# Graph attention and expert layer on one core: the update's loads issued inside the message stage, and the last group's logits between the last two messages

## The chip, the cores and the metric

The kernel runs on one core of a Trainium2 chip. The metric is the device time of one execution in microseconds; three runs of the kernel before gave 1750.99 to 1752.94, with a median of 1751.94. The core has five engines with instruction streams of their own: TensorE (PE, its weight loads are shown as PEld), VectorE (DVE), ScalarE (ACT), GpSimd (POOL) and SyncE (SP), which in this kernel issues most of the DMAs. They are joined by semaphores.

## The reference, cut to what matters

```
x: 6250 x 512, src and dst: 100000 edges sorted by dst
n   = layernorm(x)
el  = einsum(n @ W_src + b_src, attn_l)      er = einsum(n @ W_dst + b_dst, attn_r)     # 6250 x 8 each
v   = n @ W_val + b_val
e   = leaky_relu(el[src] + er[dst], 0.2);  a = exp(e - max over dst) / (sum over dst)
x1  = x + segment_sum(v[src] * a, dst)       # 6250 x 512
n1  = layernorm(x1);  r = n1 @ Wr + br;  expert = argmax(r)  (top 1 of 8, its gate is 1)
out = x1 + relu(n1 @ W1[expert] + b1[expert]) @ W2[expert] + b2[expert]
```

## The kernel before, in words

The program has five stages, one after the other: a projection stage that writes a table of 6272 rows (512 values of v and 8 logits each) to memory, the message stage, the node update, a routing stage and the expert layer. Each stage is a block of its own: all five engines meet at a barrier at its end, and none starts the next stage's instructions before that.

**The message stage** goes over 832 steps of 128 edges, 4 steps to a group, 208 groups (g = 0 to 207). For a group GpSimd gathers the table rows of its edges (four indirect DMAs). TensorE spreads the destination's logits to the edges (`spread`). VectorE's `logits(g)` makes four small instructions on them, ScalarE's `exp` turns the result into weights, and VectorE's `messages(g)` multiplies the gathered rows by the weights (a small instruction and a large one). TensorE's `accumulate(g)` sums the messages by destination in PSUM with one-hot matrices. The one-hot products are the matmuls on `msg_hot`; the profile counts 16 to a group. Whenever a block of 128 nodes is complete, TensorE opens the next block in the other half of the PSUM (two matmuls on zeros), ScalarE copies the finished one out (`evacuate_block`) and SP stores it to `sums` (`store`). There are 49 such blocks. The buffer of messages has two slots, so `messages(g)` waits until group g - 2 has been summed.

The order on each engine is the order in which the code is written. VectorE's loop body is: messages of g, logits of g + 2, one-hot matrices of g + 6. ScalarE's is: exponent of g + 2, indices of g + 8, evacuation of the blocks that end in group g, staging of g + 4. SP runs the stores alone: each waits for its block to be copied out, then for its own transfer to land. The last pass over the groups (g = 200 to 207) is written out.

**The node update** goes over 49 tiles of 128 nodes. For a tile SP loads the summed messages (`upd_agg`) and x (`upd_xt`), VectorE inverts the denominator (`upd_den`), ScalarE scales the eight heads (`upd_rst`, eight instructions), takes a root and copies the transposed tile; VectorE adds x, takes the moments and normalises; TensorE transposes and multiplies by the router weights; SP stores the row (`x_rows`). The rings of `upd_agg` and `upd_xt` have 8 tiles, and 5 tiles are loaded ahead. Ahead of these loads SP issues the loads of the router weights and bias (`upd_wr`, `upd_brb`), and VectorE and TensorE wait for both before anything else of the stage. VectorE's first instruction thus waits for `weights_in` and for tile 0.

Of the kernel before, what the change touches and what calls it, by code (L numbers as in the profile page):

```python
# [5 lines left out]
F32 = mybir.dt.float32  # L6
# [7 lines left out]
P = 128  # L14
N = 6250
E = 100000
D = 512
# [3 lines left out]
NT = -(-N // P)  # L21
NLAST = N - (NT - 1) * P
# [5 lines left out]
NG = STEPS // G  # L28
Q = 8
U = 8  # L30
# [7 lines left out]
SUM = D + H  # L38
# [14 lines left out]
class Chain:  # L53


    def __init__(self, eng, sem):
        self.eng, self.sem, self.n, self.made = eng, sem, 0, 0
# [7 lines left out]
def wait(eng, sem, value):  # L65

    if not isinstance(value, int) or value > 0:
        eng.wait_ge(sem, value)
# [15 lines left out]
def below(count):  # L84

    return lambda t: not isinstance(t, int) or t < count


def tiles(eng, chain, count, ring, step, straight=1):


    def one_pass(k):
        before = chain.made if chain else 0
        for r in range(ring):
            if not isinstance(k, int) or ring * k + r < count:
                step(ring * k + r, r, k)
        if chain and isinstance(k, int):
            chain.per = chain.made - before

    last = count // ring - 1  # L100
    for k in range(straight):
        one_pass(k)
    looped(eng, chain, straight, last, one_pass)
    for k in range(last, -(-count // ring)):
        one_pass(k)
# [7 lines left out]
def tensors(nc, ctx, tag):  # L113
    sb = lambda name, shape, dt=F32: ctx.enter_context(nc.sbuf_tensor(f"{tag}_{name}", shape, dt))
    ps = lambda name, shape, dt=F32: ctx.enter_context(nc.psum_tensor(f"{tag}_ps_{name}", shape, dt))
    sem = lambda name: ctx.enter_context(nc.semaphore(f"{tag}_{name}"))
    return sb, ps, sem
# [377 lines left out]
            tiles(pe, None, NT, 4, step, PIECES)  # L495


def message_phase(nc, c, table, dst_rows, sums):


    with ExitStack() as ctx:
        sb, ps, sem = tensors(nc, ctx, "msg")
# [45 lines left out]
        exists = below(NG)  # L548
# [9 lines left out]
        @block.sync  # L558
        def _(sp):
            sp.sem_inc(out_free, 2)  # L560

            def store(b, s, turn):
                sp.wait_ge(block_read, b + 2)
                sp.dma_start(sums[bass.ds(b * P, P), :], out[:, s * SUM:(s + 1) * SUM]).then_inc(block_out[s], 16)
                sp.wait_ge(block_out[s], 16 * (turn + 1))
                sp.sem_inc(out_free, 1)

            with sp.Fori(0, NT // 2) as k:
                for s in range(2):
                    store(2 * k + s, s, k)  # L570
            store(NT - 1, 0, NT // 2)

        @block.gpsimd
# [38 lines left out]
        def _(dve):  # L612
            link = Chain(dve, ordered)

            def turned_hots(g, q, turn):

                dve.wait_ge(dst_in[q // WG % 2], 16 * (turn + 1))
                dve.tensor_scalar(hotT[:, q % S].rearrange("p g n -> p (g n)"), dst_wide[:, q // WG % 2, q % WG],
                                  c.part[:, 0:1], None, ALU.is_equal).then_inc(hotT_ready, 1)

            def hots(g, q):

                wait(dve, summed, g - Q + 1)
                for j in range(G):
                    ins = dve.tensor_scalar(hot[:, q, j], c.lane[:, :], c.step_dst[:, bass.ds(g * G + j, 1)], None, ALU.is_equal)  # L625
                ins.then_inc(hot_ready, 1)

            def logits(g, q, turn):

                dve.wait_ge(er_ready, g + 1)  # L630
                dve.wait_ge(gathered[q], 16 * G * (turn + 1))
                wait(dve, weights_ready, g - S + 1)
                b = q % S
                link(dve.tensor_tensor(z[:, b], rows[:, q, :, D:ROW], ps_er[b][:, :, H:], ALU.add))  # L634
                link(dve.scalar_tensor_tensor(z[:, b], z[:, b], NEG_SLOPE, z[:, b], ALU.mult, ALU.max))
                link(dve.tensor_tensor(z[:, b], z[:, b], ps_er[b][:, :, 0:H], ALU.subtract))
                dve.tensor_scalar(z2[:, b], z[:, b], 0.0, None, ALU.min).then_inc(logits_ready, 1)  # L637

            def messages(g, q, b):
                dve.wait_ge(weights_ready, g + 1)  # L640
                wait(dve, summed, g - 1)
                dve.tensor_scalar(message[:, b, :, D:SUM], weight[q % S], 1.0, None, ALU.mult)
                dve.tensor_tensor(message[:, b, :, 0:D].rearrange("p g (h f) -> p g h f", h=H),  # L643
                                  rows[:, q, :, 0:D].rearrange("p g (h f) -> p g h f", h=H),
                                  weight[q % S].unsqueeze(3).broadcast_to([P, G, H, HD]), ALU.mult).then_inc(messages_ready, 1)
# [72 lines left out]
            def one_pass(k):  # L718
                for q in range(U):
                    g = U * k + q  # L720
                    messages(g, q % Q, q % 2)
                    if exists(g + 2):
                        logits(g + 2, (q + 2) % Q, U // Q * k + (q + 2) // Q)
                    if exists(g + 6):
                        turned_hots(g + 6, (q + 6) % Q, U // Q * k + (q + 6) // Q)
                        hots(g + 6, (q + 6) % Q)

            made = link.made
            one_pass(0)
            link.per = link.made - made  # L730
            looped(dve, link, 1, NPASS - 1, one_pass)
            one_pass(NPASS - 1)

        @block.scalar
# [193 lines left out]
            one_pass(NPASS - 1)  # L928


def node_update_phase(nc, c, x, sums, x1_rows, Wr, br):

    R = 8
    with ExitStack() as ctx:
        sb, ps, sem = tensors(nc, ctx, "upd")
        wr = sb("wr", [P, KC, NX])
        brb = sb("brb", [P, NX])
        agg = sb("agg", [P, R, SUM])
        xt = sb("xt", [P, R, D])
        den = sb("den", [P, 2, H])  # L940
        rst = sb("rst", [P, 2, D])
        stats = sb("stats", [P, 2, 6])
# [4 lines left out]
        ps_t = [ps(f"t{i}", [P, D]) for i in range(2)]  # L947
        ps_r = [ps(f"r{i}", [P, NX]) for i in range(2)]
        weights_in = sem("weights_in")
        tile_in = [sem(f"tile_in{i}") for i in range(R)]  # L950
        row_out = [sem(f"row_out{i}") for i in range(4)]
        den_ready, averaged = sem("den_ready"), sem("averaged")
        added, moments, std_ready, xn_ready = sem("added"), sem("moments"), sem("std_ready"), sem("xn_ready")
# [2 lines left out]
        exists = below(NT)  # L956
        block = ctx.enter_context(nc.Block())

        @block.sync
        def _(sp):  # L960
            sp.dma_start(wr[:, :, :], Wr.rearrange("(k p) n -> p k n", p=P)).then_inc(weights_in, 16)
            sp.dma_start(brb[:, :], br.rearrange("(o n) -> o n", o=1).broadcast_to([P, NX])).then_inc(weights_in, 16)

            def load(i, r):
                wait(sp, added, i - R + 1)
                n = NLAST if isinstance(i, int) and i == NT - 1 else P
                sp.dma_start(agg[:, r], sums[bass.ds(i * P, P), :]).then_inc(tile_in[r], 16)
                sp.dma_start(xt[0:n, r], x[bass.ds(i * P, n), :]).then_inc(tile_in[r], 16)

            def store(i, r):  # L970
                sp.wait_ge(xn_ready, i + 1)
                sp.dma_start(x1_rows[bass.ds(i * P, P), :], row[:, r]).then_inc(row_out[r], 16)

            def step(i, r, k):
                if exists(i + 5):
                    load(i + 5, (r + 5) % R)
                if not isinstance(i, int) or i > 0:
                    store(i - 1, (r + 3) % 4)

            for i in range(5):  # L980
                load(i, i)
            tiles(sp, None, NT, R, step)
            store(NT - 1, (NT - 1) % 4)
            for r in range(4):
                sp.wait_ge(row_out[r], 16 * -(-(NT - r) // 4))
# [475 lines left out]
        self.attn = sb("attn", [P, 2, D])  # L1461


class FfnWeights:


# [9 lines left out]
def gnn_ffn(nc, x, src, dst, W_src, b_src, W_dst, b_dst, W_val, b_val, attn_l, attn_r, Wr, br, W1, b1, W2, b2, y):  # L1476
    table = nc.dram_tensor("node_table", (NT * P, ROW), F32).ap()
    src_pad = nc.dram_tensor("src_pad", (EPAD,), I32).ap()
    dst_pad = nc.dram_tensor("dst_pad", (EPAD,), I32).ap()
    sums = nc.dram_tensor("sums", (NT * P, SUM), F32).ap()  # L1480
    x1_rows = nc.dram_tensor("x1_rows", (NT * P, XROW), F32).ap()
    dst_rows = nc.dram_tensor("dst_rows", (SCH * P * P,), BF16).ap()
    with ExitStack() as ctx:
        c = Shared(nc, ctx)
        with ExitStack() as preparation:
            w = ProjectionWeights(nc, preparation)
            prepare_phase(nc, c, w, x, table, src, dst, W_src, b_src, W_dst, b_dst, W_val, b_val, attn_l, attn_r,
                          src_pad, dst_pad, dst_rows)
        message_phase(nc, c, table, dst_rows, sums)
        node_update_phase(nc, c, x, sums, x1_rows, Wr, br)  # L1490
        f = FfnWeights(nc, ctx)
        route_phase(nc, c, f, W1, b1, W2, b2)
        ffn_phase(nc, c, f, x1_rows, y)
# [21 lines left out]
```

## Time and profile before

| | |
|---|---|
| median of three runs | 1751.94 us (1750.99 to 1752.94) |
| the profiled execution, its own time | 1752.64 us |
| its span (first to last instruction) | 1750.5 us |
| outside the span | 2.14 us |
| TensorE busy, share of the span | 1479.8 us, 85% |
| VectorE busy | 1282.4 us, 73% |
| GpSimd busy | 964.4 us, 55% |
| ScalarE busy | 531.9 us, 30% |

The page is an average over five stages with different limits. The message stage ends at about 1311 us of the span, the update at about 1459, routing at about 1493, and the expert layer fills the rest. In the page's row of 40 slices (43.8 us each) ScalarE shows 9 in the three slices of the update and 1 to 3 elsewhere, and the granted clock of TensorE (PEclk) is 5 tenths from the end of the message stage to the expert layer. Of the change only the seam between message stage and update is of interest, so the rows below are of that seam.

### The profile page before, as it was taken

How to read it: one execution, taken by the hardware profiler on the slowest of the kernel's cores; microseconds unless marked ns; L12 is line 12 of the kernel's file. 1: busy time of each engine (PE TensorE's matmuls, PEld its weight loads, DVE VectorE, ACT ScalarE, POOL GpSimd, SP SyncE). 2: the span in 40 equal slices, each digit the busy share in tenths (PEclk: the TensorE clock that was granted, in tenths of full speed). 3: DMA queues.
4: the chain of work that ended last, by engine and by line, in shares of the span. 5: the costliest groups of instructions: out<-in, count | busy, mean ns of one | idle time of the engine just before them, and what ended most of it. 6: DMA issues, size and time to landing. Idle time of an engine off the chain costs nothing. (4 is left out here: it accounts for less than half of the span.)

```text
span 1750.5 us, 40495 instructions
## 1 busy us (share of the span) xinstructions
PE 1479.8 (85%) x8584; PEld 1204.4 (69%) x8585; DVE 1282.4 (73%) x3469; ACT 531.9 (30%) x2033; POOL 964.4 (55%) x1093
## 2 busy tenths in 40 slices
PE   4999939888888888888898888988787994799996
PEld 3888827667676767766677667777666993566664
DVE  5756568878878878877888768888758998455553
ACT  1321112222222222223222323332219991122221
POOL 2300047777777777777777777777730003444442
PEclk9999969999999899999899989999995555899998
DMA  5444458878888888888888888888849987433331
GB/s 190 143 133 133 130 173 236 237 236 243 242 252 242 243 247 248 248 239 269 249 247 254 254 249 259 267 259 254 255 135 302 284 269 270 134 124 120 121 117 41
DMA packets 136685, 374.16 MB, mean 214 GB/s; under 512 B 23344, under 2 KB 27442, under 8 KB 136204
## 3 DMA queue, kind: packets, MB, share of 16 engines
q0 software_dynamic: 75968, 250.03, 48.8%
q1 hardware_dynamic: 52316, 93.79, 16.3%
q10 hardware_dynamic: 8208, 28.58, 4.9%
q14 instruction: 171, 1.40, 0.2%
q8 instruction: 22, 0.36, 0.1%
HBM read 320.29 MB, written 54.70 MB: 214 GB/s over the span
## 5 line engine op out<-in xcount | busy, mean ns | idle before, releaser
L584 POOL DMA_INDIRECT msg_rows<-node_table,msg_index x832 | 794.2, 955 | 237.8 <-issue 225.9
L855 PE MATMUL msg_ps_sum<-msg_message,msg_hot 128*128 128x260 f32 x3328 | 841.9, 408 | 28.8 <-DVE msg_message L643 23.6
L855 PEld LDWEIGHTS msg_ps_sum<-msg_message,msg_hot 128*128 128x128 f32 x3328 | 650.0, 201 | 135.7 <-issue 33.1
L643 DVE TENSOR_TENSOR msg_message<-msg_rows,msg_ps_chain 128x2048 f32<-128x2048 f32 x208 | 473.4, 2276 | 0.0
L757 ACT COPY msg_stage<-logit 128x48 bf16 x832 | 190.6, 231 | 175.0 <-issue 102.9
L840 PEld LDWEIGHTS msg_ps_chain<-msg_stage,msg_hotT 128*128 128x128 bf16 x2496 | 87.1, 96 | 174.5 <-issue 138.1
L840 PE MATMUL msg_ps_chain<-msg_stage,msg_hotT 128*128 128x16 bf16 x2496 | 93.5, 170 | 124.3 <-ACT msg_stage L757 116.0
L625 DVE TENSOR_SCALAR msg_hot<-lane,step_dst 128x128 f32<-128x128 f32 x832 | 187.3, 297 | 0.0
L455 PE MATMUL prp_ps_v<-proj,prp_xT 128*128 128x264 f32 x784 | 184.6, 389 | 0.0
L763 ACT ACTIVATE msg_ps_chain<-msg_z 128x32 f32<-128x32 f32 x208 | 41.8, 201 | 447.3 <-DVE msg_z L637 327.2
L455 PEld LDWEIGHTS prp_ps_v<-proj,prp_xT 128*128 128x128 f32 x784 | 146.7, 192 | 23.1
L634 DVE TENSOR_TENSOR msg_z<-msg_rows,msg_ps_chain 128x32 f32<-128x32 f32 x208 | 38.2, 183 | 121.4 <-issue 89.7
L1289 POOL DMA_INDIRECT out<-ffn_yo,nodes x56 | 56.7, 1013 | 119.4 <-DVE ffn_yo L1317 119.4
L1161 POOL TENSOR_SCALAR rou_place<-lane,rou_row_of 128x128 bf16<-128x128 f32 x14 | 15.6, 1133 | 183.9 <-DVE rou_row_of L1204 183.9
L1379 PE MATMUL ffn_ps_h<-w,ffn_xT 128*128 x448 | 108.2, 385 | 4.0 <-ACT ffn_xT L1349 3.4
L1394 PE MATMUL ffn_ps_y<-w,ffn_hT 128*128 x224 | 105.4, 593 | 0.6 <-ACT ffn_hT L1354 0.6
L1051 ACT ACTIVATE upd_rst<-upd_agg,upd_den 128x64 f32<-128x64 f32 x392 | 98.8, 337 | 8.8 <-DVE upd_den L998 8.8
L1316 DVE TENSOR_TENSOR ffn_yo<-ffn_ps_y,b2b 128x512 f32<-128x512 f32 x56 | 38.7, 692 | 74.4 <-PE ffn_ps_y L1394 74.4
L1379 PEld LDWEIGHTS ffn_ps_h<-w,ffn_xT 128*128 128x128 f32 x448 | 81.8, 193 | 14.6 <-issue 5.4
L1094 PEld LDWEIGHTS upd_ps_r<-upd_wr,upd_xT 128*128 128x128 f32 x392 | 89.5, 333 | 0.0
L575 POOL MEMSET msg_junk<- 1x9 f32 x1 | 0.1, 98 | 157.8 <-POOLq L125 157.8
L1094 PE MATMUL upd_ps_r<-upd_wr,upd_xT 128*128 128x8 f32 x392 | 83.9, 344 | 0.0
(188 smaller groups left out, 1310.9 us busy)
## 6 DMA issues: line engine op xcount, KB each, us to landing
msg_dst_wide<-dst_rows ACTq DMA_DIRECT2D x52, 512.0 KB
msg_rows<-node_table,msg_index POOLq DMA_INDIRECT x832, 3.9
node_table<-prp_row SPq DMA_DIRECT2D x49, 260.0 KB, 2.1
sums<-msg_out SPq DMA_DIRECT2D x49, 260.0 KB, 4.1
upd_agg<-sums SPq DMA_DIRECT2D x49, 260.0 KB, 3.7
x_rows<-upd_row SPq DMA_DIRECT2D x49, 257.0 KB, 3.9
prp_xt<-in_x SPq DMA_DIRECT2D x48, 256.0 KB, 2.8
upd_xt<-in_x SPq DMA_DIRECT2D x48, 256.0 KB, 4.5
```

What stands on the lines that cost most here:

```text
L455: ins = pe.matmul(ps_v[s][:, half, 0:PROJ // 2], xT[:, s, k * P:(k + 1) * P], w.proj[:, k, half * (PROJ // 2):(half + 1) * (PROJ // 2)], s ...
L584: pool.indirect_dma_start(out=rows[:, r, j], out_offset=None, in_=table, in_offset=bass.IndirectOffsetOnAxis(ap=index[:, r, j:j + 1], axis ...
L625: ins = dve.tensor_scalar(hot[:, q, j], c.lane[:, :], c.step_dst[:, bass.ds(g * G + j, 1)], None, ALU.is_equal)
L643: dve.tensor_tensor(message[:, b, :, 0:D].rearrange("p g (h f) -> p g h f", h=H), rows[:, q, :, 0:D].rearrange("p g (h f) -> p g h f", h=H ...
L757: ins = act.copy(stage[:, b, j].rearrange("p a l -> p (a l)"), c.logit3[:, bass.ds(at, 6 * H)])
L840: ins = pe.matmul(ps_er[e][:, j], hotT[:, e, j], stage[:, b, j, part], start=part == 0, stop=part == 2)
L855: ins = pe.matmul(ps_sum[:, half * BANK:][:, bass.ds(at, SUM // 2)], hot[:, q, j], message[:, q % 2, j, half * (SUM // 2):(half + 1) * (SU ...
L1051: ins = act.activation(rst[:, s, h * HD:(h + 1) * HD], agg[:, r, h * HD:(h + 1) * HD], ACT.Identity, scale=den[:, s, h:h + 1])
L1094: ins = pe.matmul(ps_r[s][:, :], xT[:, s, k * P:(k + 1) * P], wr[:, k], start=k == 0, stop=k == KC - 1)
L1289: pool.indirect_dma_start(out=y, out_offset=bass.IndirectOffsetOnAxis(ap=c.nodes[:, t:t + 1], axis=0), in_=yo[:, t % 2], in_offset=None, b ...
L1379: ins = pe.matmul(ps_h[:, s], xT[:, s, k * P:(k + 1) * P], f.w1[:, k, bass.ds(e * HID, HID)], start=k == 0, stop=k == KC - 1)
L1394: ins = pe.matmul(ps_y[s][:, :], hT[:, s, k * P:(k + 1) * P], f.w2[:, k, bass.ds(e * D, D)], start=k == 0, stop=k == HC - 1)
```

## The change

Three things are changed.

1. The rings `agg` and `xt` of the update and their eight semaphores are allocated ahead of the message stage and live through both stages (a new class `UpdateTiles`). They are 8 x (520 + 512) floats, 33 KB of each partition.
2. SP issues the ten loads of the first five tiles inside the message stage, after the loop of 48 stores and ahead of the 49th store. The update no longer issues them at its start.
3. In the last pass VectorE computes the logits of group 207 after the messages of group 206, no longer ahead of them.

```diff
 def message_phase(nc, c, u, table, dst_rows, sums, x):
...
             with sp.Fori(0, NT // 2) as k:
                 for s in range(2):
                     store(2 * k + s, s, k)
+            for i in range(u.ahead):
+                u.load(sp, sums, x, i, i)
             store(NT - 1, 0, NT // 2)
...
                     messages(g, q % Q, q % 2)
-                    if exists(g + 2):
+                    if isinstance(g, int) and g == NG - 2:
+                        logits(NG - 1, (NG - 1) % Q, U // Q * k + (NG - 1) % U // Q)
+                    elif isinstance(g, int) and g == NG - 3:
+                        pass
+                    elif exists(g + 2):
                         logits(g + 2, (q + 2) % Q, U // Q * k + (q + 2) // Q)
...
-            for i in range(5):
-                load(i, i)
             tiles(sp, None, NT, R, step)
...
+class UpdateTiles:
+    def __init__(self, nc, ctx):
+        sb = lambda name, shape: ctx.enter_context(nc.sbuf_tensor(name, shape, F32))
+        self.ring, self.ahead = 8, 5
+        self.agg = sb("upd_agg", [P, self.ring, SUM])
+        self.xt = sb("upd_xt", [P, self.ring, D])
+        self.tile_in = [ctx.enter_context(nc.semaphore(f"upd_tile_in{i}")) for i in range(self.ring)]
+
+    def load(self, eng, sums, x, i, r):
+        n = NLAST if isinstance(i, int) and i == NT - 1 else P
+        eng.dma_start(self.agg[:, r], sums[bass.ds(i * P, P), :]).then_inc(self.tile_in[r], 16)
+        eng.dma_start(self.xt[0:n, r], x[bass.ds(i * P, n), :]).then_inc(self.tile_in[r], 16)
```

VectorE at the end of the message stage. `msg_ps_chain1`, `2` and `3` belong to groups 205, 206 and 207; L642 and L643 are `messages`, L634 to L637 are `logits`. Before:

```order
L642 TENSOR_SCALAR msg_message<-msg_ps_chain1 128x4x8 [waits msg_summed,msg_weights_ready]
L643 TENSOR_TENSOR msg_message<-msg_rows,msg_ps_chain1 128x4x512
L634 TENSOR_TENSOR msg_z<-msg_rows,msg_ps_chain3 128x32 [waits msg_weights_ready,msg_gathered7,msg_er_ready]
L635 SCALAR_TENSOR_TENSOR msg_z<-msg_z 128x32 [waits msg_ordered]
L636 TENSOR_TENSOR msg_z<-msg_z,msg_ps_chain3 128x32 [waits msg_ordered]
L637 TENSOR_SCALAR msg_z2<-msg_z 128x32 [waits msg_ordered]
L642 TENSOR_SCALAR msg_message<-msg_ps_chain2 128x4x8 [waits msg_summed,msg_weights_ready]
L643 TENSOR_TENSOR msg_message<-msg_rows,msg_ps_chain2 128x4x512
L642 TENSOR_SCALAR msg_message<-msg_ps_chain3 128x4x8 [waits msg_summed,msg_weights_ready]
L643 TENSOR_TENSOR msg_message<-msg_rows,msg_ps_chain3 128x4x512
```

The same place on VectorE after the change:

```order
L644 TENSOR_SCALAR msg_message<-msg_ps_chain1 128x4x8 [waits msg_summed,msg_weights_ready]
L645 TENSOR_TENSOR msg_message<-msg_rows,msg_ps_chain1 128x4x512
L644 TENSOR_SCALAR msg_message<-msg_ps_chain2 128x4x8 [waits msg_summed,msg_weights_ready]
L645 TENSOR_TENSOR msg_message<-msg_rows,msg_ps_chain2 128x4x512
L636 TENSOR_TENSOR msg_z<-msg_rows,msg_ps_chain3 128x32 [waits msg_weights_ready,msg_gathered7,msg_er_ready]
L637 SCALAR_TENSOR_TENSOR msg_z<-msg_z 128x32 [waits msg_ordered]
L638 TENSOR_TENSOR msg_z<-msg_z,msg_ps_chain3 128x32 [waits msg_ordered]
L639 TENSOR_SCALAR msg_z2<-msg_z 128x32 [waits msg_ordered]
L644 TENSOR_SCALAR msg_message<-msg_ps_chain3 128x4x8 [waits msg_summed,msg_weights_ready]
L645 TENSOR_TENSOR msg_message<-msg_rows,msg_ps_chain3 128x4x512
```

The four instructions of `logits(207)` have gone past the two of `messages(206)`; the exponent of ScalarE that waits for them, and what stands behind it there, moves with them.

SP across the seam, before (the row with L568 is the end of the store loop, the L564 under it is the 49th store):

```order
L568 COMPARE_AND_BRANCH
L564 DMA sums<-msg_out 128x520 [waits msg_block_read]
L501 UNCONDITIONAL_BRANCH [waits msg_block_out0]
L959 UNCONDITIONAL_BRANCH [waits barrier_Pool_Activation_PE_DVE_SP_release]
L961 DMA upd_wr<-in_L0_ffn_Wr 128x4x8
L962 DMA upd_brb<-in_L0_ffn_br 128x8
L967 DMA upd_agg<-sums 128x520
L968 DMA upd_xt<-in_x 128x512
```

and after (two of the ten loads ahead of the store are shown; three more pairs stand above them):

```order
L1476 DMA upd_agg<-sums 128x520
L1477 DMA upd_xt<-in_x 128x512
L564 DMA sums<-msg_out 128x520 [waits msg_block_read]
L501 UNCONDITIONAL_BRANCH [waits msg_block_out0]
L963 UNCONDITIONAL_BRANCH [waits barrier_Pool_Activation_PE_DVE_SP_release]
L965 DMA upd_wr<-in_L0_ffn_Wr 128x4x8
L966 DMA upd_brb<-in_L0_ffn_br 128x8
L1476 DMA upd_agg<-sums 128x520
L1477 DMA upd_xt<-in_x 128x512
```

Ten loads now stand ahead of the last store and of the barrier; behind the weights' loads come those of tile 5 on.

## Rows read from the trace of the kernel before

**Rows 1.** Windows over the seam: busy us (xinstructions) per engine, clock, DMA, GB/s.

```profile
core 0: us, PE busy (x) PEld busy (x) DVE busy (x) ACT busy (x) POOL busy (x), PEclk, DMA share, GB/s
1292.00:1294.00 2.00, 1.97 (x20) 1.45 (x19) 1.38 (x3) 0.58 (x3) 0.00 (x0) 1.00 0.24 93
1330.00:1340.00 10.00, 9.68 (x46) 9.30 (x45) 9.51 (x31) 9.95 (x39) 0.00 (x0) 0.50 0.95 289
```

**Rows 2.** Timeline, end of the message stage: start, us, engine, what, [idle before <- releaser].

```profile
1292.99 5.52 PE L855 MATMUL msg_ps_sum<-msg_message,msg_hot 128*128 128x260 f32 x24
1294.99 0.18 DVE L634 TENSOR_TENSOR msg_z<-msg_rows,msg_ps_chain 128x32 f32<-128x32 f32 x1
1295.66 0.18 DVE L637 TENSOR_SCALAR msg_z<-msg_z 128x32 f32<-128x32 f32 x1
1295.87 0.20 ACT L763 ACTIVATE msg_ps_chain<-msg_z 128x32 f32<-128x32 f32 x1 [2.50 <-DVE msg_z L637]
1296.86 0.19 DVE L642 TENSOR_SCALAR msg_message<-msg_ps_chain 128x32 f32<-128x32 f32 x1 [1.03 <-PE msg_ps_sum L855]
1296.97 2.28 DVE L643 TENSOR_TENSOR msg_message<-msg_rows,msg_ps_chain 128x2048 f32<-128x2048 f32 x1
1298.57 8.93 PE L855 MATMUL msg_ps_sum<-msg_message,msg_hot 128*128 128x260 f32 x40
1298.95 0.59 ACT L775 COPY msg_out<-msg_ps_sum  x1 [2.88 <-PE msg_ps_sum L847]
1300.59 0.19 DVE L642 TENSOR_SCALAR msg_message<-msg_ps_chain 128x32 f32<-128x32 f32 x1 [1.34 <-PE msg_ps_sum L855]
1300.70 2.28 DVE L643 TENSOR_TENSOR msg_message<-msg_rows,msg_ps_chain 128x2048 f32<-128x2048 f32 x1
1307.33 0.39 PE L847 MATMUL msg_ps_sum<-zeros_bf 128*128 128x260 bf16 x2
1307.94 0.59 ACT L775 COPY msg_out<-msg_ps_sum  x1 [8.40 <-PE msg_ps_sum L847]
```

**Rows 3.** The store's line, 1298 to 1302 (two rows), then SP's release of its buffer.

```profile
L564 SPq DMA_DIRECT2D sums<-msg_out x1: 332/332/332, 1299.7 to 1299.7; - x1
...
DMA to landing us min/median/max: 2.3/2.3/2.3
...
L566 SPq EVENT_SEMAPHORE  x2: 17/17/17, 1302.0 to 1310.7; - x2
```

**Rows 4.** Timeline, start of the update.

```profile
1310.98 0.40 SPq L961 DMA_DIRECT2D upd_wr<-in_L_ffn_Wr  x1
1311.43 0.50 SPq L962 DMA_DIRECT2D upd_brb<-in_L_ffn_br  x1
1311.98 0.42 SPq L967 DMA_DIRECT2D upd_agg<-sums  x1
1312.92 0.43 SPq L967 DMA_DIRECT2D upd_agg<-sums  x1
1316.27 0.17 DVE L997 TENSOR_SCALAR upd_den<-upd_agg 128x8 f32<-128x8 f32 x1 [13.29 <-DMA upd_xt<-in_x]
1316.39 0.43 SPq L968 DMA_DIRECT2D upd_xt<-in_x  x1
1316.71 3.92 ACT L1051 ACTIVATE upd_rst<-upd_agg,upd_den 128x64 f32<-128x64 f32 x16 [8.18 <-DVE upd_den L998]
1316.87 0.65 SPq L967 DMA_DIRECT2D upd_agg<-sums  x1
```

**Rows 5.** DMA issues with size and us to landing, by narrow windows of issue.

```profile
upd_wr<-in_L_ffn_Wr SPq DMA_DIRECT2D x1, 16.0 KB, 1.9
upd_brb<-in_L_ffn_br SPq DMA_DIRECT2D x1, 4.0 KB, 3.3
upd_agg<-sums SPq DMA_DIRECT2D x1, 260.0 KB, 4.2
upd_xt<-in_x SPq DMA_DIRECT2D x1, 256.0 KB, 5.7
```

More of the change, by code:

```diff
@@ L495, in _, with message_phase @@
             tiles(pe, None, NT, 4, step, PIECES)
-def message_phase(nc, c, table, dst_rows, sums):
+def message_phase(nc, c, u, table, dst_rows, sums, x):
     with ExitStack() as ctx:
@@ L928, in _, with node_update_phase @@
             one_pass(NPASS - 1)
-def node_update_phase(nc, c, x, sums, x1_rows, Wr, br):
+def node_update_phase(nc, c, u, x, sums, x1_rows, Wr, br):
     R = 8
@@ L937, in node_update_phase @@
         brb = sb("brb", [P, NX])
-        agg = sb("agg", [P, R, SUM])
-        xt = sb("xt", [P, R, D])
+        agg, xt, tile_in = u.agg, u.xt, u.tile_in
         den = sb("den", [P, 2, H])
@@ L949, in node_update_phase @@
         weights_in = sem("weights_in")
-        tile_in = [sem(f"tile_in{i}") for i in range(R)]
         row_out = [sem(f"row_out{i}") for i in range(4)]
@@ L965, in load @@
                 wait(sp, added, i - R + 1)
-                n = NLAST if isinstance(i, int) and i == NT - 1 else P
-                sp.dma_start(agg[:, r], sums[bass.ds(i * P, P), :]).then_inc(tile_in[r], 16)
-                sp.dma_start(xt[0:n, r], x[bass.ds(i * P, n), :]).then_inc(tile_in[r], 16)
+                u.load(sp, sums, x, i, r)
             def store(i, r):
@@ L1488, in gnn_ffn @@
                           src_pad, dst_pad, dst_rows)
-        message_phase(nc, c, table, dst_rows, sums)
-        node_update_phase(nc, c, x, sums, x1_rows, Wr, br)
+        with ExitStack() as update:
+            u = UpdateTiles(nc, update)
+            message_phase(nc, c, u, table, dst_rows, sums, x)
+            node_update_phase(nc, c, u, x, sums, x1_rows, Wr, br)
         f = FfnWeights(nc, ctx)
```

## The prediction

> **What bounds the kernel now.** The page's averages say little about a seam between two stages, so I read windows over the seam first, then the timeline across it, then the landing times of the DMAs on it.
>
> The windows [rows 1] show two regimes. From 1292 us TensorE is busy at a granted clock of 1.00 (2.4 GHz), while GpSimd has finished its gathers and the DMA engines go quiet (a share of 0.24): the tail of the message stage is TensorE working off what is left. In the update ScalarE is busy 9.95 us of 10, TensorE 9.68 at a clock of 0.50 (1.2 GHz) and the DMA engines 0.95 of their time: ScalarE bounds it, and two others stand close behind.
>
> The timeline [rows 2] gives the tail. TensorE sums without a gap: 24 matmuls from 1292.99 in 5.52 us, then 40 from 1298.57 in 8.93 us, then the opening of a block that ends at 1307.72. That is four groups (204 to 207), 0.223 to 0.230 us to a matmul. VectorE waits for TensorE ahead of both last messages (1.03 and 1.34 us). So VectorE does not set the end of this stage.
>
> The update begins [rows 4] with SP's first issue at 1310.98, and its real start is VectorE's first `upd_den` at 1316.27, 5.29 us later, released by the landing of tile 0. From ScalarE's first `upd_rst` at 1316.71 the stage runs on its bounding engine, so what matters is how far this first instruction moves. A later gap does not help: the 16 instructions of tiles 0 and 1 take 3.92 us in one piece.
>
> **The change part by part.**
>
> *Rings allocated earlier.* No instruction is added. The buffers of the message stage lie 33 KB further on in each partition. I take 0; no row prices it, and the only bound that I can give is the spread of the three runs, 1 us either way.
>
> *Logits of group 207 behind the messages of 206.* Ahead of the messages of 206 stood four instructions from 1294.99 to 1295.84, 0.85 us. They are followed by 1.03 us of waiting for TensorE [rows 2], so taking them away starts nothing earlier: gain 0. Then the messages of 206 end at 1299.25 and the logits run to about 1300.0 (1294.99 lay 0.09 before the end of the large instruction ahead of it, so 1299.16 + 0.85). The exponent takes 1300.04 to 1300.24. The messages of 207 began at 1300.59, held by TensorE, so they still begin there: 0.3 us to spare. If they came late, TensorE would want them only after 24 of its 40 matmuls, 1298.57 + 24 x 0.223 = 1303.9, and they end at 1302.98: 0.9 us more. Cost 0; bounds from -0.85 (all four instructions worth something) to +1 (that the cover is a microsecond short).
>
> *What stands behind the exponent on ScalarE.* This is the hidden part of that edit. The exponent of 207 is ahead of the evacuation of block 47 there. It ran at 1295.87, and the evacuation ran at 1298.95 when TensorE had closed the block. Now the exponent ends at 1300.24, and the evacuation follows some branches later; I take 1300.6 to 1301.2 instead of 1298.95 to 1299.54, 1.65 us later. TensorE needs it at 1307.3, so there it is covered. But SP's store of this block goes from 1299.7 to 1301.4, and it lands 2.3 us after issue [rows 3] at 1303.7. SP waits for that before it leaves the loop.
>
> *Ten loads ahead of the last store.* SP leaves the loop at about 1303.9 (1302.0 to 1302.2 without the late exponent). Ten issues took 1316.87 - 1311.98 = 4.9 us in the update [rows 4], so SP comes to the last store at 1308.8; before, it was issued at 1308.6, when the last block had been copied [rows 2]. The issue alone costs 0.2 us. The transfers cost more. In the update the third load was issued at 1312.92 and took 4.2 us, the tenth at 1316.39 and took 5.7 us [rows 4, 5]: they landed at 1317.1 and 1322.1, so a load of 256 to 260 KB passes each 5.0/7 = 0.71 us. Issued from 1303.9, with the first landing after 2.3 us like a single store, the tenth lands at 1303.9 + 2.3 + 9 x 0.71 = 1312.6. The last store has its 260 KB behind that, on the same queue: 1313.3. Before, SP released its buffer at 1310.7 [rows 3]. The barrier goes 0.3 us after that, so SP's first issue of the update is at 1313.6 instead of 1310.98: +2.6 us.
>
> The Trainium skill bears on this step, in the page "DMA: Bandwidth & Descriptors", section "Queues, rings and completion order": on each DMA engine the descriptors of one issuing engine's ring are consumed in ring order. The landing times [rows 5], each later by 0.71 us although issued every 0.49, agree with it. It speaks against the placing of these loads: by it the store can't pass them, which gives the +2.6 us; without it the store would land 2.1 us after its issue as before, and the barrier would move by 0.2.
>
> *The start of the update.* The weights' loads come first as before. The bias was issued 0.45 us after SP's start and landed after 3.3 us [rows 5], 3.75 us after SP's start; `upd_den` of tile 0 waited 5.29, for the tile. With the tile there, VectorE waits for the bias alone and starts after 3.8 us: -1.5 us. So most of the start gap stays, since the small loads are not moved. The bounds are 0.45 + 1.9 = 2.35 us (the bias as quick as the router weights), which gives -2.9, and 5.29 (the bias no quicker than the tile), which gives 0.
>
> The same page of the Trainium skill, section "Rules for kernel authors", has the rule that speaks for the change: issue a DMA early, compute, and wait late, and its fixed cost is hidden. The trace would allow 5.29 us for it if every load of the start were early; two of them are not, which leaves the 1.5 us.
>
> *The rest of the update.* Tiles 1 to 4 are there from the start, and tile 5 is issued 0.9 us after the barrier. ScalarE ran without a gap after 1316.71 anyway, so nothing more comes of it. The end of the update, the routing and the expert layer shift as a whole.
>
> **The sum.** Logits 0, barrier +2.6, start of the update -1.5: +1.1 us. On the profiled execution's own time, 1752.64 us (span 1750.5 and 2.14 around it), that is 1753.7. This execution lies 0.70 above the median of the three runs, so for the median I forecast 1751.94 + 1.1 = 1753.0 us: no change that can be told, since a difference of 0.2%, 3.5 us, is about what a measurement of this kernel can tell from none.
>
> **The rivals.**
>
> *The last store does not wait for the loads.* If a write to memory passes reads into the core, or the loads are spread so that the store's part gets through early, the barrier moves by 0.2 us and the start gains 1.5: -1.3 us, 1750.6. For it: no row shows a store behind a burst of loads. Against it: the steady growth of the landing times.
>
> *The loads start early or the bias lands fast.* If ScalarE's evacuation isn't held by the exponent, the loads go out at 1302.2, the store lands at 1302.2 + 2.3 + 10 x 0.71 = 1311.6, the barrier moves by 0.9 and the sum is -0.6 us. If the bias takes 1.9 us, it is 2.6 - 2.9 = -0.3 us. Both: -2.0. That is 1750 to 1751.6. For the second: `upd_wr`, ahead of the bias, landed after 1.9 us. Against the first: the exponent stands ahead of the evacuation in ScalarE's stream, and its input exists only at 1300.
>
> *The burst holds the barrier up (slower).* The mechanism is the same queue, its price the time that one load takes. In the update a tile moves 260 + 256 + 257 KB in 2.70 us, 0.90 us to a transfer, at a DMA share of 0.95 [rows 1]. At 0.90 in place of 0.71 the eleven transfers take 1.9 us more and the sum is +3.0 us. At 0.95 it passes 3.5 us and is a slowdown that can be told; at 1.0, or with the loads out a microsecond later, it is about +4, 1756. Against it: outside the steady state nothing but these loads is on the queues, and at 0.71 us they ran under the same conditions.
>
> *The messages' tail or something further on moves.* Group 207 late by up to 1 us, the logits worth 0.85, the clock of TensorE rising at another moment in the expert layer, or the buffers' new places: a few microseconds of either sign, on no row of the seam.
>
> *The change does not do what it says.* The ten loads do stand ahead of the store in SP's order. What can fail is that they bring anything, and that is the forecast.
>
> **How the numbers follow.** Forecast 0.50; store free of the loads 0.17; early loads or fast bias 0.15; slower through the burst 0.09; something elsewhere 0.09. The first three lie within 0.2% of 1751.94 (1748.4 to 1755.4) nearly always. Faster by over 0.2% needs more than all gains together (-2.9 from the bias with the barrier unmoved is -2.7), so it has part of the last case, 0.05. Slower has most of the burst rival and a third of the last, 0.10. Within 0.2%: 0.85. The range runs from 1749.6, the store rival less a microsecond for the spread of the medians, to 1756.0, the burst rival.
>
> **What would show each step.** In the profile after: `logits(207)` ending near 1300.0 and the messages of 207 starting near 1300.6 with TensorE as the releaser, its 40 matmuls still without a gap; the evacuation of block 47 near 1300.6; ten load issues from about 1303.9; the last store's landing near 1313.3, 4.5 us after issue instead of 2.1; SP's first issue of the update near 1313.6; `upd_den` 3.8 us later at 1317.4, released by `upd_brb`. The forecast is wrong if the last store lands within 2.5 us of its issue, if `upd_den` waits for less than 3 or more than 5 us after SP's start, or if the update or a later stage takes more than a microsecond more or less than before.

## The result

The changed kernel is slower. Its median is 1755.55 us over 16 runs (1751.98 to 1760.02), against 1751.82 us over 16 runs of the kernel before; the ratio is 1.0023, with a 95% interval of 1.0016 to 1.0030. The forecast was 1753.0 us in a range of 1749.6 to 1756.0: the time lies in the range, but the likeliest case, no change that can be told, is not what came. A second comparison of the same two kernels gave 1755.26 against 1752.48 us, a ratio of 1.0014 (1.0005 to 1.0023). The profiled execution took 1754.19 us with a span of 1752.4; before it was 1752.64 and 1750.5.

| | before | after |
|---|---|---|
| profiled execution, span | 1752.64, 1750.5 us | 1754.19, 1752.4 us |
| PE, DVE, POOL, ACT busy | 1479.8, 1282.4, 964.4, 531.9 | 1483.3, 1284.0, 965.6, 531.8 |
| last block opening on TensorE starts | 1307.33 | 1307.70 |
| SP's first issue of the update | 1310.98 | 1315.50 |
| first `upd_den` on VectorE | 1316.27 | 1319.03 |
| first `upd_rst` on ScalarE | 1316.71 | 1319.47 |

The busy times tell nothing here; the seam does. From the start of the last block opening to the first `upd_rst` it is 9.38 us before and 11.77 us after: 2.4 us more. This length, which I call the seam from here on, is the measure for all kernels below: in their profiles the last block opening began anywhere from 1304.8 to 1311.2 us, so that times from the span's start carry up to a few microseconds that have nothing to do with the seam.

The timeline of the changed kernel over the seam (start, us, engine and line, what, idle before and its releaser), which answers to [rows 2] and [rows 4]:

```profile
1297.23 0.19 DVE L644 TENSOR_SCALAR msg_message<-msg_ps_chain 128x32 f32<-128x32 f32 x1 [1.78 <-PE msg_ps_sum L861]
1298.93 8.93 PE L861 MATMUL msg_ps_sum<-msg_message,msg_hot 128*128 128x260 f32 x40
1299.53 0.18 DVE L636 TENSOR_TENSOR msg_z<-msg_rows,msg_ps_chain 128x32 f32<-128x32 f32 x1
1300.41 0.20 ACT L769 ACTIVATE msg_ps_chain<-msg_z 128x32 f32<-128x32 f32 x1 [6.66 <-DVE msg_z L639]
1300.96 0.19 DVE L644 TENSOR_SCALAR msg_message<-msg_ps_chain 128x32 f32<-128x32 f32 x1 [0.59 <-PE msg_ps_sum L861]
1301.28 0.59 ACT L781 COPY msg_out<-msg_ps_sum  x1 [0.67 <-issue]
1304.56 0.34 SPq L1476 DMA_DIRECT2D upd_agg<-sums  x1
...
1307.70 0.39 PE L853 MATMUL msg_ps_sum<-zeros_bf 128*128 128x260 bf16 x2
...
1308.74 0.43 SPq L1477 DMA_DIRECT2D upd_xt<-in_x  x1
1309.22 0.43 SPq L564 DMA_DIRECT2D sums<-msg_out  x1
1315.50 0.38 SPq L965 DMA_DIRECT2D upd_wr<-in_L_ffn_Wr  x1
1315.92 0.50 SPq L966 DMA_DIRECT2D upd_brb<-in_L_ffn_br  x1
...
1319.03 0.17 DVE L997 TENSOR_SCALAR upd_den<-upd_agg 128x8 f32<-128x8 f32 x1 [15.69 <-DMA upd_brb<-in_L_ffn_br]
...
1319.47 3.93 ACT L1051 ACTIVATE upd_rst<-upd_agg,upd_den 128x64 f32<-128x64 f32 x16 [10.57 <-DVE upd_den L998]
```

The events come in the order that the prediction gave: the messages of 207 still wait for TensorE (0.59 us), the 40 matmuls stand in one piece of 8.93 us as before, and ScalarE's copy of block 47 now comes behind the exponent with 0.67 us of its own issue. SP then issues ten loads and the last store. What is longer than forecast is the hole between 1309.22 and 1315.50. The landing times say what fills it. Issues of the changed kernel with size and us to landing: the third load, the last store, the bias.

```profile
upd_agg<-sums SPq DMA_DIRECT2D x1, 260.0 KB, 3.6
sums<-msg_out SPq DMA_DIRECT2D x1, 260.0 KB, 5.9
upd_brb<-in_L_ffn_br SPq DMA_DIRECT2D x1, 4.0 KB, 3.1
```

The last store landed 5.9 us after its issue, at 1315.1; the store of block 47 in the kernel before took 2.3 [rows 3]. The windows of the changed kernel (busy us and instructions by engine, clock, DMA share, GB/s) show no engine of the core computing after 1309 us. The DMA engines are full until 1314 (a share of 0.92 to 1.06 in each microsecond from 1307 on), not always at the same rate, and nearly idle for the last microsecond before the landing:

```profile
1307.00:1308.00 1.00, 1.00 (x6) 0.59 (x5) 0.00 (x0) 0.00 (x0) 0.00 (x0) 1.00 1.05 353
...
1311.00:1312.00 1.00, 0.00 (x0) 0.00 (x0) 0.00 (x0) 0.00 (x0) 0.00 (x0) 0.73 0.92 298
...
1313.00:1314.00 1.00, 0.00 (x0) 0.00 (x0) 0.00 (x0) 0.00 (x0) 0.00 (x0) 0.50 1.05 407
1314.00:1315.00 1.00, 0.00 (x0) 0.00 (x0) 0.00 (x0) 0.00 (x0) 0.00 (x0) 0.50 0.23 87
```

Behind the seam nothing moved much: from the first `upd_rst` to the first matmul of the expert layer's first product it is 181.9 us before and 181.7 after, and from there to the end of the span 251.9 and 251.2.

### The profile page after: what moved, and what is told of

Same layout as the page of the kernel before. It is cut to its first block and busy times, and to the rows that moved or that the text cites. A ratio compares the mean times of both kernels' runs of the same rounds, so it can differ in the third digit from the quotient of the medians.

```text
span 1752.4 us, 40495 instructions
## 1 busy us (share of the span) xinstructions
PE 1483.3 (85%) x8584; PEld 1206.0 (69%) x8585; DVE 1284.0 (73%) x3469; ACT 531.8 (30%) x2033; POOL 965.6 (55%) x1093
## 5 line engine op out<-in xcount | busy, mean ns | idle before, releaser
L1379 PEld LDWEIGHTS ffn_ps_h<-w,ffn_xT 128*128 128x128 f32 x448 | 81.3, 191 | 14.5 <-issue 5.4
```

Of the source, the lines that this page charges most:

```text
L1379: ins = pe.matmul(ps_h[:, s], xT[:, s, k * P:(k + 1) * P], f.w1[:, k, bass.ds(e * HID, HID)], start=k == 0, stop=k == KC - 1)
```

## The experiments

The theory is that the transfers decide: what is in flight when the last store is issued holds its landing and with it the barrier, and behind the barrier the small loads hold VectorE. The rivals are that the logits' new place, the rings' new place, or something outside the seam costs the time. All kernels ran beside the kernel before; ratios are to it, with 95% intervals.

| kernel | ratio | seam, us | SP's first update issue after the last block opening | `upd_den` after that |
|---|---|---|---|---|
| before | | 9.38 | 3.65 | 5.29 |
| changed | 1.0023 (1.0016 to 1.0030) | 11.77 | 7.80 | 3.53 |
| changed, again | 1.0014 (1.0005 to 1.0023) | 11.61 | 7.59 | 3.58 |
| loads only | 1.0001 (0.9991 to 1.0011) | 10.46 | 6.56 | 3.45 |
| logits only | 1.0005 (0.9996 to 1.0014) | 9.21 | 3.63 | 5.14 |
| rings only | 1.0006 (0.9996 to 1.0017) | 9.25 | 3.65 | 5.15 |
| two tiles | 0.9996 (0.9986 to 1.0006) | 7.65 | 3.65 | 3.55 |
| store first | 1.0010 (1.0000 to 1.0019) | 12.72 | 6.80 | 5.48 |
| store on ScalarE's queue | 1.0012 (1.0001 to 1.0022) | 11.86 | 7.87 | 3.55 |
| loads in mid loop | 0.9985 (0.9976 to 0.9994) | 7.73 | 3.63 | 3.65 |
| small loads early | 0.9986 (0.9977 to 0.9995) | 7.54 | 3.61 | 3.49 |
| small loads early, tiles late | 0.9983 (0.9972 to 0.9994) | 6.60 | 6.03 | 0.12 |
| all early | 0.9965 (0.9952 to 0.9979) | 4.19 | 3.62 | 0.13 |
| all early, landing deferred | 0.9963 (0.9949 to 0.9976) | 2.55 | 1.98 | 0.13 |

The last two columns and the 0.44 us from `upd_den` to `upd_rst` make up the seam. The seam comes from one profile of each kernel, the ratio from several executions. In microseconds the two differ by up to 1.6 (loads only: seam +1.1, medians -0.5; changed kernel: +2.4 and +3.7), so the ratios alone can't rank kernels whose seams are a microsecond apart.

**Loads only.** The logits are back in their old place:

```diff
-                    if isinstance(g, int) and g == NG - 2:
-                        logits(NG - 1, ...)
-                    elif isinstance(g, int) and g == NG - 3:
-                        pass
-                    elif exists(g + 2):
+                    if exists(g + 2):
```

> The changed kernel with the logits of group 207 back ahead of the messages of 206; the ten loads stay ahead of the last store. Queue theory (the last store lands behind the ten loads, and that holds the barrier): the exponent of 207 no longer delays the evacuation of block 47, so the loads are issued about 1.6 us earlier; the last store lands about 1.6 us earlier, and SP's first issue of the update comes 2.9 us after the kernel before instead of 4.5. The upd_den of tile 0 still waits 3.5 us after it. In sum about +1 us against the kernel before, about 1.5 us quicker than the changed kernel. Rival (the logits alone make the change slow, or the rings' place): the time is that of the kernel before, or that of the changed kernel.

Its timeline, SP's first load, the last store and the first issue of the update:

```profile
1299.84 0.34 SPq L1472 DMA_DIRECT2D upd_agg<-sums  x1
...
1305.14 0.39 PE L849 MATMUL msg_ps_sum<-zeros_bf 128*128 128x260 bf16 x2
...
1306.36 0.35 SPq L564 DMA_DIRECT2D sums<-msg_out  x1
1311.70 0.38 SPq L961 DMA_DIRECT2D upd_wr<-in_L_ffn_Wr  x1
```

The first load comes 5.30 us ahead of the block opening instead of 3.14, the first issue of the update 6.56 us behind it instead of 7.80: 2.9 us later than before, as expected. The ratio says no change, the seam +1.1 us, which is inside its interval. So the late exponent, through SP's store of block 47, costs 1.3 us of the changed kernel's 2.4. The loads went out 2.16 us earlier and the barrier came only 1.24 us earlier: from the first load's issue to the landing of the tenth it took 10.8 us here and 9.8 in the changed kernel. One of the ten issues lasted 1.26 us in place of 0.43; what held it is not shown.

**Logits only**, in the kernel before.

```diff
-                    if exists(g + 2):
+                    if isinstance(g, int) and g == NG - 2:
+                        logits(NG - 1, ...)
+                    elif isinstance(g, int) and g == NG - 3:
+                        pass
+                    elif exists(g + 2):
```

> The kernel before with only the logits of group 207 moved behind the messages of 206. Queue theory: the store of block 47 is late by 1.6 us but nobody waits for it; the messages of 207 start within 0.1 us of TensorE's release; SP's first issue of the update is where it was, time the same within 0.5 us. Rival (the tail's cover is too thin): TensorE's 40 last matmuls are no longer in one piece and the stage ends 0.5 to 1 us later.

The seam is 9.21 us and the 40 matmuls take 8.93 us in one piece. The logits' place alone costs nothing that shows; only together with loads that wait for SP does it cost. The two edits interact.

**Rings only.** The rings are allocated ahead of the message stage, the ten loads issued at the update's start, the logits in their old place:

```diff
-            for i in range(u.ahead):
-                u.load(sp, sums, x, i, i)
             store(NT - 1, 0, NT // 2)
...
+            for i in range(u.ahead):
+                u.load(sp, sums, x, i, i)
             tiles(sp, None, NT, R, step)
```

> The rings and their semaphores allocated ahead of the message stage, but all loads issued at the update's start and the logits in their old place. Queue theory: no difference, 0 +- 0.5 us. Rival (the buffers' new places cost time in the message stage): the message stage is longer by some of the 3.7 us that the changed kernel lost, with the end of the last one-hot matmuls more than 0.5 us later than before.

Seam 9.25 us, last block opening at 1306.50 (before: 1307.33). The rival falls: the buffers' place costs nothing that shows.

**Two tiles.** As loads only, with `range(2)` ahead of the last store and `range(2, 5)` at the update's start.

> As the kernel with the loads only, but two tiles (four loads) ahead of the last store, three at the update's start. Queue theory: six transfers of about 0.76 us less in front of the last store; the four loads have passed (issued from about 1303, landed by about 1307.5) before the store is issued, so it lands 2.1 us after its issue as before, SP's first issue moves by under 0.3 us, and upd_den starts 3.5 us after it: about 1.5 to 1.8 us faster than before. Rival (the start of the update gains nothing, or any load in the message stage costs there): the same time as before or more.

Its timeline:

```profile
1309.65 0.35 SPq L564 DMA_DIRECT2D sums<-msg_out  x1
1312.07 0.38 SPq L961 DMA_DIRECT2D upd_wr<-in_L_ffn_Wr  x1
...
1315.62 0.17 DVE L995 TENSOR_SCALAR upd_den<-upd_agg 128x8 f32<-128x8 f32 x1 [11.55 <-DMA upd_brb<-in_L_ffn_br]
```

With six transfers fewer, 2.42 us pass from the last store's issue to SP's next, as in the kernel before, and the gain at the start stays: seam -1.7 us. That is the dose that the theory wants. The ratio, 0.9996, is too coarse to say more than that it is no loss.

**The changed kernel again.**

> The changed kernel once more, to separate what the seam costs from what varies between programs and runs. The seam (start of the last block opening on TensorE to the first upd_rst on ScalarE) was 2.4 us longer than before in the profile, the medians stood 3.7 us apart. Queue theory: the seam is again 2.4 us longer, and the medians here stand 2 to 4 us apart. Rival (something else in the stages costs the other 1.3 us): a stage outside the seam is a microsecond longer than in the kernel before in this profile too.

The seam was +2.2 us, and from the first `upd_rst` to the expert layer's first matmul it took 181.9 us; from there to the end of the span 252.2 (before: 251.9): no stage behind the seam is longer by a microsecond. This interval holds the seam's 0.13%, the first one (0.16 to 0.30%) does not quite. Whether another microsecond is lost in the message stage, whose end varies by more than that between profiles, stays open.

**Loads in mid loop.** The store loop is cut and the loads go between, the logits as before the change:

```diff
-            with sp.Fori(0, NT // 2) as k:
+            with sp.Fori(0, 8) as k:
                 for s in range(2):
                     store(2 * k + s, s, k)
             for i in range(u.ahead):
                 u.load(sp, sums, x, i, i)
+            with sp.Fori(8, NT // 2) as k:
+                for s in range(2):
+                    store(2 * k + s, s, k)
             store(NT - 1, 0, NT // 2)
```

> The logits in their old place; the ten loads are issued after the 16th of the 48 stores instead of ahead of the 49th, the weights still at the update's start. Queue theory: the last store lands 2.1 us after its issue, the barrier is where it was, and upd_den starts 3.5 us after SP's first issue, held by the bias: the seam is 1.8 us shorter than before and the time 1 to 2 us less. Rival (loads in the message stage take DMA time from the gathers, share 0.85): the message stage is longer by up to 10 x 0.76 = 7.6 us and the time is more than before.

The barrier is where it was, the seam 1.65 us shorter, and the last block opening starts at 1307.39 us against 1307.33. That time varies by more between profiles, but the medians, 2.2 us lower, say the same: the ten loads beside the gathers cost nothing that shows. The same loads that cost when issued at 1304 us gain when issued at 849.

**Small loads early.** All tile loads at the update's start, but the router weights and the bias issued at the start of SP's part of the message stage:

```diff
             sp.sem_inc(out_free, 2)
+            sp.dma_start(u.wr[:, :, :], Wr.rearrange("(k p) n -> p k n", p=P)).then_inc(u.weights_in, 16)
+            sp.dma_start(u.brb[:, :], br.rearrange("(o n) -> o n", o=1).broadcast_to([P, NX])).then_inc(u.weights_in, 16)
...
```

> Only the two small loads are moved to the message stage's start; all tile loads are issued at the update's start. Tile 0 is then issued 0.9 us earlier and has no small packets ahead of it: upd_den about 3.3 us after SP's first issue instead of 5.3, the seam 1 to 2 us shorter. With the run before it this shows that the small loads alone and the tiles alone each give 1 to 2 us and both together 5: each hides the other. Rival (the small loads cost nothing): seam unchanged.

Seam -1.84 us: 20 KB moved gain as much as 2.6 MB moved.

**Small loads early, tiles late**: the same on the kernel with the loads only.

> The loads ahead of the last store as in the change, the logits in their old place, and the two small loads moved to the message stage's start. Queue theory: the barrier is as late as in the kernel with the loads only (SP's first issue 6.5 us after the last block opening), but upd_den starts with it: the seam is 7.0 to 7.2 us, 2.3 us shorter than before. Rival (the two effects don't add): it differs from 10.5 minus 3.4 by more than 0.7 us.

VectorE starts 0.12 us after SP, released by the barrier. The barrier still comes 2.4 us later than before. The seam, 6.60 us, is 0.5 under the sum of the parts and 0.4 under what was expected. The barrier makes up this 0.5 (6.03 us behind the opening and not 6.56): the ten loads took 10.3 us from the first issue to the tenth landing, and 10.8 in loads only. Why they were quicker is not shown.

**All early**: both, with the tile loads in mid loop.

> As the kernel with the loads after the 16th store, and the two small loads of router weights and bias issued at the message stage's start. Queue theory: nothing of the update's start is left to land, so upd_den starts with the barrier: the seam falls from 9.4 us to about 4.2, 5.1 us less, and the time by 4.5 to 5.5 us. Rival (the start is bounded by something other than landings): no better than the same kernel with the weights late, 1 to 2 us.

Its timeline:

```profile
1304.79 0.39 PE L854 MATMUL msg_ps_sum<-zeros_bf 128*128 128x260 bf16 x2
...
1308.41 0.34 SPq L1476 DMA_DIRECT2D upd_agg<-sums  x1
1308.54 0.17 DVE L994 TENSOR_SCALAR upd_den<-upd_agg 128x8 f32<-128x8 f32 x1 [8.10 <-PEq L501]
1308.98 3.92 ACT L1048 ACTIVATE upd_rst<-upd_agg,upd_den 128x64 f32<-128x64 f32 x16 [2.99 <-DVE upd_den L995]
```

`upd_den` is released by the barrier (L501), no longer by a DMA. The two parts alone gave 1.65 and 1.84 us; together they give 5.19, since each hid the other. The time is 0.35% under the kernel before (0.21 to 0.48%, 5 executions), 6 us.

**Store first.** In the changed kernel the last store is issued ahead of the ten loads and waited for behind them:

```diff
+            sp.wait_ge(block_read, NT + 1)
+            sp.dma_start(sums[bass.ds((NT - 1) * P, P), :], out[:, 0:SUM]).then_inc(block_out[0], 16)
             for i in range(u.ahead):
                 u.load(sp, sums, x, i, i)
-            store(NT - 1, 0, NT // 2)
+            sp.wait_ge(block_out[0], 16 * (NT // 2 + 1))
```

> The changed kernel with the ten loads issued behind the last store instead of ahead of it, and SP waiting for the store's landing after them. Queue theory: the store lands 2.1 us after its issue, but SP stands in its ten issues of 0.48 us until 4.9 us after it, so the barrier comes about 3.4 us later than before; the ten loads then pass until about 8 us after SP leaves the message stage's last wait, and the weights stand behind them in the ring, so upd_den starts only when they have passed: the seam is 13 to 14.5 us against 9.4 before and 11.7 in the changed kernel, and the time 4 to 5 us more than before. Rival (only the store's landing behind the loads costs anything): the barrier is where it was before and the seam is 7.6 us.

Its timeline:

```profile
1308.06 0.39 PE L855 MATMUL msg_ps_sum<-zeros_bf 128*128 128x260 bf16 x2
...
1309.29 0.34 SPq L572 DMA_DIRECT2D sums<-msg_out  x1
...
1313.97 0.44 SPq L1479 DMA_DIRECT2D upd_xt<-in_x  x1
1314.86 0.38 SPq L967 DMA_DIRECT2D upd_wr<-in_L_ffn_Wr  x1
...
1320.34 0.17 DVE L999 TENSOR_SCALAR upd_den<-upd_agg 128x8 f32<-128x8 f32 x1 [16.63 <-DMA upd_brb<-in_L_ffn_br]
```

SP comes to the barrier only after its ten issues, 3.15 us later than before, and the bias waits behind the loads, 5.48 us. The seam is 12.72 us, a little under the 13 to 14.5 expected, and longer than the changed kernel's. So the store ahead of the loads is no cure: SP's issue time takes the place of the landing. The time was expected 4 to 5 us over the kernel before; the medians are 2.4 us apart and the interval ends at 3.3, so that part of the expectation missed.

**Store on ScalarE's queue.** As the changed kernel, but ScalarE issues the last store after its last copy, and SP waits for it:

```diff
             for i in range(u.ahead):
                 u.load(sp, sums, x, i, i)
-            store(NT - 1, 0, NT // 2)
+            sp.wait_ge(block_out[0], 16 * (NT // 2 + 1))
...
             one_pass(NPASS - 1)
+            act.wait_ge(block_read, NT + 1)
+            act.dma_start(sums[bass.ds((NT - 1) * P, P), :], out[:, 0:SUM]).then_inc(block_out[0], 16)
```

> The changed kernel with the last store issued by ScalarE's queue, the ten loads ahead of it on SP's. Queue theory (the store's place in SP's ring holds it): it lands after about 3 us instead of 5.9, since it only shares the DMA engines with the loads; SP's first issue of the update comes 2.5 to 3 us earlier than in the changed kernel. The weights stand behind what is left of the loads, so that upd_den starts 4 to 5.5 us after that; the seam is 10 to 11 us. Rival (the DMA engines' throughput holds it, whatever the ring): it lands 5 us or more after its issue and SP's first issue is where it was in the changed kernel.

This expectation fell. Its timeline, the store's issue on ScalarE's queue (ACTq) and SP's next issue behind the barrier:

```profile
1312.43 0.39 ACTq L838 DMA_DIRECT2D sums<-msg_out  x1
1312.44 0.44 SPq L1479 DMA_DIRECT2D upd_xt<-in_x  x1
1319.05 0.38 SPq L967 DMA_DIRECT2D upd_wr<-in_L_ffn_Wr  x1
```

SP's first issue comes 6.62 us after the store's, against 6.28 in the changed kernel. The queues of the same kernel by windows of a microsecond (packets, MB, share of 16 engines; q1 is SP's queue, q10 ScalarE's), for 1314 to 1315, 1315 to 1316, 1316 to 1317 and 1317 to 1318:

```profile
q1 hardware_dynamic: 188, 0.35, 105.9%
...
q1 hardware_dynamic: 135, 0.24, 91.3%
q10 hardware_dynamic: 1, 0.00, 0.5%
...
q1 hardware_dynamic: 168, 0.31, 81.8%
q10 hardware_dynamic: 35, 0.07, 18.6%
...
q1 hardware_dynamic: 120, 0.22, 57.1%
q10 hardware_dynamic: 100, 0.19, 47.9%
```

From its issue at 1312.43 to 1316 the store's queue moves a single packet, and 100 of its 144 packets (0.27 MB in all) go in the microsecond from 1317, as the loads run out. ScalarE's queue is not slow by itself: in the same profile it took a load of 512 KB at 1254.77, beside GpSimd's gathers. Its landing, and its queue from 1256 to 1257:

```profile
msg_dst_wide<-dst_rows ACTq DMA_DIRECT2D x1, 512.0 KB, 4.9
...
q10 hardware_dynamic: 39, 0.16, 39.9%
```

That load (a store alone on this queue was not run) had moved 39 packets within 2.3 us of its issue, at a DMA share of 0.76 to 0.91 against about 1.0 here. So a place in SP's queue is not needed to hold the store: the loads hold it from another queue as well. Whether by what the DMA engines already have in hand, or earlier, where the transfers are made up, is not shown. The Trainium skill, page "DMA: Bandwidth & Descriptors", section "Queues, rings and completion order", says of the end of a transfer that its semaphore lands only after every earlier write from that DMA engine, across its queues; that fits a store that lands with the loads, though no run here separates it from a store that simply moves late. The late first packet is shown by the windows alone, and why it is so late stays open.

**All early, landing deferred.** On top of all early, the last store is issued but not waited for in the message stage; the wait stands ahead of the load of tile 48, and the buffer and its semaphores outlive the stage:

```diff
-            store(NT - 1, 0, NT // 2)
+            sp.wait_ge(block_read, NT + 1)
+            sp.dma_start(sums[bass.ds((NT - 1) * P, P), :], out[:, 0:SUM]).then_inc(block_out[0], 16)
...
             def load(i, r):
                 wait(sp, added, i - R + 1)
+                if isinstance(i, int) and i == NT - 1:
+                    sp.wait_ge(u.block_out[0], 16 * (NT // 2 + 1))
                 u.load(sp, sums, x, i, r)
...
```

> The kernel with the loads after the 16th store and the small loads at the stage's start, and in addition the 49th store's landing is no longer waited for before the barrier but only ahead of the load of tile 48 in the update; its buffer and semaphores outlive the message stage. Theory (the store's landing is what holds the barrier, the update needs nothing else): SP is at the barrier right after its issue, 1.7 to 2.0 us earlier than when it waited, and the seam falls from 4.2 to 2.3 to 2.6 us; the time is 6.5 to 7.5 us below the kernel before. Rival (the barrier or the engines' change of block takes that time anyway): the seam stays at 4.2 us and the time at 5 to 6 us below.

Its timeline:

```profile
1308.00 0.39 PE L855 MATMUL msg_ps_sum<-zeros_bf 128*128 128x260 bf16 x2
...
1309.23 0.34 SPq L579 DMA_DIRECT2D sums<-msg_out  x1
1309.98 0.34 SPq L1481 DMA_DIRECT2D upd_agg<-sums  x1
...
1310.55 3.92 ACT L1051 ACTIVATE upd_rst<-upd_agg,upd_den 128x64 f32<-128x64 f32 x16 [1.35 <-DVE upd_den L998]
```

From the store's issue to SP's next it takes 0.75 us instead of 2.4; the seam is 2.55 us. The time, 1745.43 us against 1751.92 (0.9963, 5 executions), is the best of all. Against all early the two intervals overlap, so that this last step is shown by the seam and not by the time.

## Why the prediction was right or wrong

*Logits 0, and the cover on TensorE:* right. The messages of 207 were released by TensorE, and logits only left the seam as it was.

*The late evacuation and its store:* right in mechanism, and a little short. I put the copy at 1300.6 and the first load at 1303.9; with the 0.37 us by which this profile's tail lies later, that is 1304.27, and it was 1304.56: 0.3 us more. Loads only shows that this edge of the second edit is worth 1.3 us once loads stand behind it.

*The ten loads ahead of the last store:* the term that was mis-sized. I forecast the barrier 2.6 us later; counted from the last block opening it was 4.15 us later. Of the 1.5 us, 0.3 is the later first load; 0.7 is the start of the burst, where I had the third load land 3.7 us after the first issue, by the 2.3 us of a lone store and twice 0.71, and it landed after 4.5 (1305.42 + 3.6); and 0.4 is the pace behind it, eight landings from 1309.0 to 1315.1, 0.76 us each and not 0.71. The rows of before had the start: there the third load landed 5.1 us after the first load's issue [rows 4, 5]. The sum did not use it: it took the 2.3 us of a lone store for the first landing and gave no row for a first load.

*Place in the queue:* I argued that the store can't pass the loads in SP's ring. That the store waits is right. That the ring is what makes it wait is not borne out: on ScalarE's queue SP got past the store 6.6 us after its issue, against 6.3 in the changed kernel. The growing landing times of [rows 5], which I took as agreeing with the ring's order, would also come of DMA engines that are full.

*The start of the update:* 3.53 us after SP's first issue, forecast 3.8; released by the bias, as forecast.

*The sum:* +1.1 us forecast, +2.4 in one profile's seam and +2.2 in the other. The barrier's 1.5 us too little is offset by 0.3 at the start of the update, by luck. The sum lies between the forecast and the +3.0 to +4 of my slower rival, but not by that rival's price: it had 0.90 to 1.0 us to a load, and 0.76 was measured. More came of the late start of the burst (0.7 us) than of its pace (0.4). Of the 2.6 us between forecast and median the seam explains 1.3; for the rest no profile shows a place. In the second comparison the medians stand 2.8 us apart, 0.6 more than the seam. That the time lies in the range owes much to the range's upper end, which was set by the rival's price. I had given 0.10 to slower by more than 0.2%, and the first comparison says 0.23%, the second 0.14%. "No change that can be told" was too strong: with 16 runs on each side, less than 0.2% could be told here.

## What to carry to other kernels

A transfer that is issued early must be early enough to be gone before the next thing that anyone waits for: loads just ahead of a stage's last store moved the barrier by more than they saved, and the same loads half a stage earlier cost nothing that showed. When several loads hold a start, each hides the others: moving the tiles or the small weights alone gave 1.7 and 1.8 us, both together 5.2. And a small reorder on one engine is free only as long as nothing is added behind what it delays.

## What the hardware showed that I had not expected

A store on ScalarE's queue, issued while SP's queue still had 1.8 MB to move, moved one packet in its first 3.5 us, and SP got past its landing 6.6 us after the issue (on SP's queue with nothing ahead of it: 2.4 us). With no other load in flight ahead of them the bias, 4 KB, took 3.0 to 3.3 us to land where the router weights, 16 KB and issued just ahead, took 1.8 to 1.9; behind ten loads, in store first, it was 5.0 and 4.7. And ten loads of 256 to 260 KB beside the gathers of the message stage cost nothing that showed (0.9985).
